# Filler matmuls cut from 72 to 28 per tile, and two weight loads moved behind the stage they were issued ahead of

### Which function is being tuned?

```
mod = (silu(c) @ wmod).reshape(4, 6, 1, 2048)            # sa, ca, ga, sb, cb, gb
h = layernorm(x) * (1 + ca) + sa
q, k, v = h @ Wq.T + bq, h @ Wk.T + bk, h @ Wv.T + bv    # 16, 8, 8 heads of 128
q, k = rope(q), rope(k)
qp, kp = feats(q), feats(k)       # x/|x|, product with R, sin and cos
kv  = einsum('bhsf,bhsd->bsfd', kp, v)
out = einsum('bhsf,bsfd->bhsd', qp, kv)
x = x + ga * (out.reshape(b, s, 2048) @ Wo.T + bo)
h = layernorm(x) * (1 + cb) + sb
x = x + gb * (routed_experts(h, top 2 of 8) + shared_expert(h))
```

### What does the change do?

`emit_warm` issues 28 matmuls per tile where it issued 72. The weight and bias loads of a projection block are issued by the block itself, so those of the first two blocks of each half now come after the LayerNorm stage (half 0) and after the middle stage (half 1) in program order. The bias rows go over all eight lanes of the GpSimd queue in turn instead of over lanes 4 to 7. The diff, cut to its core:

```diff
-        def emit_qkv_wdma(ob):
+        def emit_qkv_block(sh, ob):
             wname, wbi = wsrc[ob]
             wkey = f"awblk{ob % 2}"
             sch.dma("gpsimd", lambda g, wname=wname, wbi=wbi, ob=ob: g.dma_start(
                 blkbuf(ob % 2)[:].rearrange("p (c n) -> p c n", c=NIC),
                 dram[wname][wbi]), lanes=(4, 5, 6, 7),
                 writes=W(ar_aw, wkey, (ob % 2) * 16384, (ob % 2 + 1) * 16384))
...
             sch.dma("gpsimd", lambda g, bsrc=bsrc, ob=ob, brow=brow: g.dma_start(
                 brow, dram[bsrc][0:1, (ob % 2) * 512:(ob % 2) * 512 + 512]),
-                lanes=(4, 5, 6, 7), writes=[f"brow{ob % 2}"])
-
-        def emit_qkv_block(sh, ob, skip_dma=False):
-            if not skip_dma:
-                emit_qkv_wdma(ob)
...
+                writes=[brkey])
             for t in range(8):
...
-        emit_qkv_wdma(0)
-        emit_qkv_wdma(1)
         for t in range(8):
             emit_ln1_tile(0, t, True, None, lnxsA,
...
         for ob in range(6):
-            emit_qkv_block(0, ob, skip_dma=(ob < 2))
+            emit_qkv_block(0, ob)
...
-        emit_qkv_wdma(0)
-        emit_qkv_wdma(1)
...
         for t in range(8):
             if t:
                 emit_mid_B(0, t - 1)
...
-            emit_warm(72)
+            emit_warm(28)
         emit_mid_B(0, 7)
         for ob in range(6):
-            emit_qkv_block(1, ob, skip_dma=(ob < 2))
+            emit_qkv_block(1, ob)
```

More of the change, by code:

```diff
@@ L595, in emit_qkv_wdma @@
                 writes=W(ar_aw, wkey, (ob % 2) * 16384, (ob % 2 + 1) * 16384))
+            isq, isv = ob < 2, ob >= 4
             bsrc = ["bq", "bq", "bk", "bk", "bv", "bv"][ob]
             brow = brows[0:1, (ob % 2) * 512:(ob % 2) * 512 + 512]
+            brkey = f"brow{ob % 2}"
             sch.dma("gpsimd", lambda g, bsrc=bsrc, ob=ob, brow=brow: g.dma_start(
                 brow, dram[bsrc][0:1, (ob % 2) * 512:(ob % 2) * 512 + 512]),
-                lanes=(4, 5, 6, 7), writes=[f"brow{ob % 2}"])
-        def emit_qkv_block(sh, ob, skip_dma=False):
-            if not skip_dma:
-                emit_qkv_wdma(ob)
[L605 to L608, removed]
+                writes=[brkey])
             for t in range(8):
@@ L846, in _build, with emit_warm, wfn @@
             return nc
-        emit_qkv_wdma(0)
-        emit_qkv_wdma(1)
+        def emit_warm(n):
+            def wfn(tt):
+                for _ in range(n):
+                    ins = tt.matmul(pb0[:, 0:512], identb[:], cosbuf[:, 0:512],
+                                    start=True, stop=True)
+                return ins
+            sch.op("tensor", wfn, reads=["identb", "cosbuf"],
+                   writes=W(ar_p0, "warm", 0, 2048))
         for t in range(8):
```

### Where does the old version spend its time?

How to read it: one execution, slowest core, us unless ns; L and a number is a source line. 1 busy time by engine, 2 the same in 40 slices (tenths; PEclk the granted TensorE clock), 3 DMA queues, 4 the chain that set the end, 5 groups by cost and what they waited for, 6 DMA issues and landing times.

```text
span 3927.3 us, 33439 instructions; the slowest of 8 cores (3890.1 to 3927.3 us)
## 1 busy us (share of the span) xinstructions
PE 2657.2 (68%) x11400; PEld 1144.8 (29%) x11400; DVE 1356.7 (35%) x2504; ACT 379.6 (10%) x422; POOL 171.2 (4%) x294
## 2 busy tenths in 40 slices
PE   4359653443993333395379678986899679976886
PEld 1124221221341111142134323432344234432332
DVE  0556255554542445445522112220222022211203
ACT  0211212112111111101100000000000000000000
POOL 0000000000001011000000000000000000000000
PEclk8569865665996656596589889997999789988998
DMA  9513300000134454620054575249542864447547
GB/s 168 108 43 68 75 16 14 25 17 14 27 60 72 86 102 89 157 41 1 0 108 82 111 238 147 57 79 246 193 92 55 182 219 107 92 96 229 169 73 269
DMA packets 84945, 395.18 MB, mean 101 GB/s; under 512 B 7184, under 2 KB 7440, under 8 KB 75312
## 3 DMA queue, kind: packets, MB, share of 16 engines
q0 software_dynamic: 41536, 208.26, 29.8%
q1 hardware_dynamic: 33696, 146.98, 10.7%
q10 hardware_dynamic: 9552, 37.80, 2.8%
HBM read 538.26 MB, written 46.20 MB: 149 GB/s over the span
## 4 chain that ended last, share of the span: by engine, by line
PE 53%; DMA 24%; DVE 12%; issue 7%; ACT 3%; DVEq 0%; POOL 0%; ACTq 0%; POOLq 0%; SPq 0%
PE pb L1054 22%; PE pb L618 9%; PE pb L1130 8%; DMA AW<-wmod 7%; DMA AW<-w2i 4%; DMA AW<-w2scr 4%; PE pb L819 4%; DMA w2scr<-AW 3%; PE pb L922 3%; DMA AW<-w1i 3%; PE pb L429 2%; PE pb L578 2%; DVE AMS L1142 1%; DVE AHT L583 1%; DVE AMS L786 1%
## 5 line engine op out<-in xcount | busy, mean ns | idle before, releaser
L1054 PE MATMUL pb<-AHT,AW 128*128 128x512 bf16 x4608 | 1012.9, 383 | 62.7 <-DMA AW<-w1i 46.3
L1130 PE MATMUL pb<-AW,AOT 128*128 128x512 bf16 x2304 | 592.6, 424 | 275.3 <-DMA AW<-w2i 144.6
L1054 PEld LDWEIGHTS pb<-AHT,AW 128*128 128x128 bf16 x4608 | 452.4, 99 | 622.9 <-issue 94.6
L1130 PEld LDWEIGHTS pb<-AW,AOT 128*128 128x128 bf16 x2304 | 241.8, 107 | 626.1 <-issue 416.7
L618 PE MATMUL pb<-AW,AHT 128*128 128x512 bf16 x1536 | 352.6, 383 | 0.0
L1142 DVE TENSOR_TENSOR AMS<-pb,AMS 128x2048 f32<-128x2048 f32 x40 | 91.7, 2292 | 711.7 <-PE pb L1130 709.6
L578 PE MATMUL pb<-identf,AX 128*128 128x128 f32 x256 | 98.9, 444 | 277.8 <-ACT AX L539 238.7
L429 PE MATMUL pb<-AW,scol 128*1 128x512 bf16 x384 | 135.6, 530 | 126.5 <-DMA AW<-wmod 111.7
L1078 ACT ACTIVATE AMS<-AMS 128x1024 f32<-128x1024 f32 x64 | 67.6, 1056 | 1465.4 <-DVE AMS L1075 1465.4
L1080 DVE TENSOR_TENSOR AMS<-pb,AMS 128x1024 f32<-128x1024 f32 x64 | 78.4, 1225 | 377.8 <-PE pb L1054 377.8
L618 PEld LDWEIGHTS pb<-AW,AHT 128*128 128x128 bf16 x1536 | 143.5, 98 | 183.5 <-issue 27.3
(11 more groups left out here) (150 smaller groups left out, 1818.8 us busy)
## 6 DMA issues: line engine op xcount, KB each, us to landing
AW<-w2scr SPq DMA_DIRECT2D x54, 2048.0 KB, 8.9
AW<-wmod POOLq DMA_DIRECT2D x24, 2048.0 KB, 18.2
w2scr<-AW ACTq DMA_DIRECT2D x18, 2048.0 KB
AW<-w1i POOLq DMA_DIRECT2D x32, 1024.0 KB, 8.1
AW<-w3i POOLq DMA_DIRECT2D x32, 1024.0 KB, 8.9
AW<-w2i POOLq DMA_DIRECT2D x16, 2048.0 KB, 23.2
AX<-xin SPq DMA_DIRECT2D x16, 1024.0 KB, 4.8
AW<-wqt POOLq DMA_DIRECT2D x4, 2048.0 KB, 15.7
```

Of the source, the lines that this page charges most:

```text
L1054: ins = tt.matmul(pu[:, th * 512:(th + 1) * 512], slot(sl)[:, ic * 128:(ic + 1) * 128], ahtb[:, ic * 1024 + th * 512: ic * 1024 + (th + 1) ...
L1130: ins = tt.matmul(pw[:, ob * 512:(ob + 1) * 512], hebuf[:, hc * 1024 + tau * 128: hc * 1024 + tau * 128 + 128], slot(ws)[:, ob * 512:(ob + ...
```

### How fast was the old version?

| what | value |
|---|---|
| time, median of 3 runs | 3941.26 us (3932.28 to 3943.78) |
| profiled execution | 3928.95 us, span of its slowest core 3927.3 us |
| busy share of the span | TensorE 68%, VectorE 35%, ScalarE 10%, GpSimd 4% |
| mean granted TensorE clock, eight cores | 0.804 to 0.813 of full speed |
| chain that ended last, by engine | TensorE 53%, DMA 24%, VectorE 12%, issue 7%, ScalarE 3% |
| of that chain, the filler matmuls | 4% |

### What did the forecast say?

The middle stage was taken as a serial chain through eight filler blocks longer than the VectorE work beside them. Idle of 65.5 us less 8 x 0.55 us gives 61 us off, 3880 us, range 3864 to 3900.

### Did it help?

Faster: a run takes 1.7% less time than it did.

The changed kernel takes 3868.98 us (median of 10 runs) against 3940.1 us for the kernel before in the same comparison. The ratio is 0.9826, 95% interval 0.9806 to 0.9846, so of 3940.1 us 61 to 76 us are gone, 68.6 us in the middle. The profiled execution took 3868.75 us, the span of its slowest core is 3867.2 us.

The account below looks back on a forecast made before the run.

Parts of the forecast that it names:

- What bounds the stage: Middle of the first half of the keys: filler blocks outlast what they hide; VectorE idles 65.5 us over eight waits.
- Where the gain stops: Blocks of 28 take 8.7 us against 9.5 to 9.8 us of VectorE work; about 0.55 us per wait stays.
- The clock: Filler blocks run at clock 0.50 for 5.4 us, then 1.00; without the rise 28 would take 12 us, 3898 us.
- The feared case: Next projection stays at half clock without long fillers: up to 190 us more, 4070 us; chance of slower 0.03.
- Loads for the second half: Loads move near 942 us, their block starts near 1010 us; two in series with bias rows take about 40 us: hidden.
- Loads and bias rows for the first half: Ahead of the first LayerNorm, the weight loads stay where they are on their queue and cost nothing.
- The size: Whole kernel: 65.5 - 8 x 0.55, 61 us off the path, 3880 us.

### Why was the prediction right, and where it missed?

**What bounds the stage: right.** The prediction read the filler block as longer than the VectorE work beside it, by VectorE's idle time in front of the first small product: 65.5 us over eight waits. After the change these waits are 3.8 us, 61.7 us less, where 61 us were forecast, and the stretch from the first filler to the last projection matmul is 62.6 us shorter on the slowest cores (704.9 to 642.3 us). This is the main cause of the result. With 30 fillers and nothing else changed the kernel took 3867.2 us against 3939.2 us for the kernel before, a ratio of 0.9807 (0.9787 to 0.9827); with the weight loads and bias lanes changed alone it took 3935.2 us, 0.9992 (0.9978 to 1.0005).

**Where the gain stops: right.** Fillers were to pay only down to the length of the work they run beside, 9.5 to 9.8 us (10.0 us in the last tile after the change). Blocks of 28 were forecast at 8.7 us and take 7.5 to 8.8 us, as some have fewer than 13 matmuls at half clock; TensorE then idles up to 2.6 us until VectorE is ready. With no fillers at all the kernel took 3880.1 us (0.9848, interval 0.9821 to 0.9875), no less than with 28. A rule such as "each filler costs 0.18 us", which fits the step from 72 to 28, would have given 3829 us.

**The clock: right.** The forecast let the short block begin at half clock and rise within it. In the last tile of the changed kernel the granted clock is 0.50 over the first 2 us of the block, 0.96 over the stretch 938 to 947 us and 0.62 over the next 8 us. Before the change the first 13 matmuls of a block took 5.4 us (0.42 us each) at 0.50, and the other 59 took 13 us (0.22 us each) at 1.00. The Trainium skill, page "TensorE: Matmul & The Clock Gate", section "Wait — 56ns, not 53.3ns?", states 426.7 ns from start to start for 512 columns at 1.2 GHz and 215.7 ns at 2.4 GHz; the trace agrees. The feared case, a projection that stays at half clock, did not come. Its first 32 matmuls, before the change, after it, and without any filler:

```profile
1009.83 5.98 PE L618 MATMUL pb<-AW,AHT 128*128 128x512 bf16 x16
1016.06 3.63 PE L618 MATMUL pb<-AW,AHT 128*128 128x512 bf16 x16
```

```profile
954.47 5.91 PE L612 MATMUL pb<-AW,AHT 128*128 128x512 bf16 x16
960.63 3.63 PE L612 MATMUL pb<-AW,AHT 128*128 128x512 bf16 x16
```

```profile
956.03 5.93 PE L612 MATMUL pb<-AW,AHT 128*128 128x512 bf16 x16
962.22 3.63 PE L612 MATMUL pb<-AW,AHT 128*128 128x512 bf16 x16
```

In the kernel without fillers the clock is at 0.50 through the whole stage, and the projection blocks take 187.8 us from the start of the first matmul to the start of the last, 187.7 us with 28 fillers and 187.8 us with 72. So the fillers, long or short, buy the projection nothing that shows.

**Loads for the second half: right.** They go out about 60 us ahead of their block and no matmul waits for them. The forecast had them one after the other with a bias row behind each, 40 us in all; they were issued within 1.4 us of each other, as these bias rows fell on other lanes.

**Loads and bias rows for the first half: the step that missed.** The prediction said that they stay where they are on the queue and cost nothing. Their order is the same, but the bias row now shares its lane with the weight load just ahead of it and waits 18.5 us for its landing, and GpSimd issues nothing meanwhile. The second load goes out at 127.6 us and not at 119.1 us, and the input of the second LayerNorm tile, in flight beside it, is waited for 14.9 us in place of 9.1 us. It costs up to 6 us before the first projection: from the first transpose to the first projection matmul it is 132.8 to 137.7 us over the cores, and was 131.0 to 131.7 us. With the bias rows back on their old lanes that stretch took 131.1 to 132.2 us. The prediction looked at whether the weights would land in time and not at what their later transfer would run into.

**The size.** 61 us were forecast, 68.6 us measured, interval 61 to 76 us. The two profiled executions differ by 60.1 us: 62.6 us gained in the stage, 7.2 us lost ahead of it (6.1 us of it by the lane, 2.3 us ahead of the first transpose without a known cause, 1.2 us gained), 4.7 us less in the rest, where cores differ by 35 us and more. That this lies so near the forecast is in part luck: the loss ahead of the stage, which the forecast put at nothing, is nearly made up by the last term, which was not forecast. The profiled execution of the kernel before was itself 11 us under its median (3928.95 against 3940.1 us), so what the medians have beyond the traces is not located.

**The kernel that hid the gain.** With 28 fillers and nothing else changed, the program measured 0.9928 and 0.9900 of the kernel before in two sessions, about half of the gain missing; its neighbour with 30 fillers had all of it. The loss shows already in the first LayerNorm, before any filler: there TensorE started each transpose 0.24 us after VectorE's signal and not 0.14 us. Ahead of a transpose TensorE waits for two semaphores, its own and VectorE's. In that program the wait for its own stands behind the wait for VectorE's, in all others ahead of it, and the kernel's scheduler sorts them by Python object numbers (`sorted(deps)`, keyed by `id`) and not by what they wait for. The other kernels also differ among themselves in where ScalarE's semaphore stands, so differences of a few us between two of them cannot be read.

**What stays open.** No run changed the order of the waits alone, so its share of the missing 40 us is not measured. Not located are the 2.3 us ahead of the first transpose and what the medians have beyond the traces.

### What carries over to other kernels?

Filler work on an engine costs what it reaches beyond the work beside it. Read that from the idle time of the engine that waits behind it, and cut the filler to that length; cutting further gives nothing, and here nothing was lost either. When a semaphore lane is reassigned, look at who shares it now: a small transfer behind a large one on the same lane stops the whole issuing queue until the large one lands (18.5 us here), and the transfers behind it then meet other traffic. When a variant measures oddly, compare a stretch in which both programs have the same operations before explaining the difference by the change, and compare the waits there too, in their order. A scheduler that emits several waits ahead of an instruction should put the one that is released last at the end, and should not sort by a number that the kernel's text does not fix.

### What did the runs show of the hardware?

TensorE takes its waits for semaphores one behind another, and a wait that has nothing left to wait for still costs 0.106 us when it stands behind the one that is released last. With that order TensorE started a transpose 0.241 us after VectorE's semaphore update, with the other order 0.135 us (medians of 224 transposes, within 0.001 us of this on all eight cores, in two runs of one program against six other kernels). With the other order the same wait was over while the transpose before it still ran. The program with the slow order took some 40 us of 3900 longer than its neighbours.
